# Two of 52 edge groups summed on the chip by one-hots instead of being scattered to DRAM

## The diff under test

The third pair (groups 4 and 5) is no longer ranked and scattered. Its hidden rows stay on the chip in `dense`. In a round of kind "dense", one for each of the 25 buckets, all 16 tiles of the pair are compared by VectorE with that bucket's nodes (`firsts` holds 25 times the column number, `dense_at` the edge's `src` minus the bucket's number) and summed by TensorE. The other 25 pairs form phases of 8, 8, 5, 3 and 1. The node terms become rounds of kinds "h", "z" and "check", in the same two PSUM banks as the sums, with VectorE taking the results; the bias of "h" is a 65th row of the weights instead of a second matmul. Rounds are queued by a budget of tiles a group (20, or 28 before group 18), which a round may now overrun. `sums` starts at zero and every round adds to it. The scatter has no bounds check: a slot that is too large is clamped to a spare row behind the slots. The output is stored in two parts by partitions.

```diff
-    PAIRS = [8, 8, 5, 3, 2]
+    DENSE_PAIRS = [2]
+    DENSE_GROUPS = [2 * i + v for i in DENSE_PAIRS for v in (0, 1)]
+    DK = 2 * K
+    SCATTER_PAIRS = [i for i in range(NP) if i not in DENSE_PAIRS]
+    SCATTER_GROUPS = [2 * i + v for i in SCATTER_PAIRS for v in (0, 1)]
+    PAIRS = [8, 8, 5, 3, 1]
     NPH = len(PAIRS)
     STARTS = [sum(PAIRS[:ph]) for ph in range(NPH + 1)]
-    assert STARTS[-1] == NP
+    assert STARTS[-1] == len(SCATTER_PAIRS)
+    FIRST_GROUP = [2 * SCATTER_PAIRS[STARTS[ph]] for ph in range(NPH)] + [NG]
...
     def expected(ph):
-        edges = min(E_REAL, STARTS[ph + 1] * 2 * GE) - STARTS[ph] * 2 * GE
+        edges = sum(min(E_REAL, (i + 1) * 2 * GE) - i * 2 * GE for i in SCATTER_PAIRS[STARTS[ph]:STARTS[ph + 1]])
         return edges / NB
 
     C = [math.ceil((expected(ph) + 4 * math.sqrt(expected(ph))) / 128) for ph in range(NPH)]
...
+    def matmuls(v):
+        kind, ph, b0, m = v
+        return m * C[ph] if kind == "sum" else DK if kind == "dense" else 2 * m
+
+    ROUNDS_FROM, DENSE_TO = 7, 32
+    A_GROUP, A_DENSE_GROUP = 20, 28
+    rounds = []
     after = [[] for _ in range(NG)]
-    waiting = list(range(NT0))
-    for g in range(NG):
-        tiles = 0
-        while waiting:
-            ph, b0, m = rounds[waiting[0]]
-            if g < 2 * STARTS[ph + 1] + 1 or tiles + m * C[ph] > TILES_A_GROUP:
-                break
-            tiles += m * C[ph]
-            after[g].append(waiting.pop(0))
-    left_over = waiting
+    queues = [[v for v in sum_rounds if v[1] < NPH - 1], dense_rounds, node_rounds]
+    for g in range(ROUNDS_FROM, NG):
+        room = A_DENSE_GROUP if g < FIRST_GROUP[1] else A_GROUP
+        for queue in queues:
+            while queue and room > 0:
+                kind, ph = queue[0][:2]
+                if kind == "sum" and g < FIRST_GROUP[ph + 1] + 1:
+                    break
+                if kind == "dense" and g <= 2 * DENSE_PAIRS[ph] + 2:
+                    break
+                room -= matmuls(queue[0])
+                after[g].append(len(rounds))
+                rounds.append(queue.pop(0))
+    assert not queues[1] and not queues[2]
+    left_over = list(range(len(rounds), len(rounds) + len(queues[0])))
+    rounds += queues[0] + tail_rounds
+    NT0 = len(rounds) - len(tail_rounds)
+    sum_no = {r: n for n, r in enumerate(r for r, v in enumerate(rounds) if v[0] == "sum")}
+    round_of = {n: r for r, n in sum_no.items()}
+    hot_no = {r: n for n, r in enumerate(r for r, v in enumerate(rounds) if v[0] in ("sum", "dense"))}
+    first_round = [min(r for r, v in enumerate(rounds) if v[0] == "sum" and v[1] == ph) for ph in range(NPH)]
+
...
+    def last_touch(r):
+        kind, ph, b0, m = rounds[r]
+        return max([q for q in range(r) if rounds[q][0] in ("sum", "dense") and rounds[q][2] < b0 + m and b0 < rounds[q][2] + rounds[q][3]],
+                   default=None)
 
...
+            count(firsts[:], [[NB, BN]], 0, 0)
             count(marks[:], [[1, BN]], 1, 0).then_inc(S["const"], 1)
...
-                u = g % PB
-                if g == 2 * PAIRS_BEFORE_CLEAR:
+            for n, g in enumerate(SCATTER_GROUPS):
+                u = n % PB
+                if n == 2 * PAIRS_BEFORE_CLEAR:
                     pool.wait_ge(s_fill[0], 16 * len(CLEAR_PIECES))
-                if g and g % 2 == 0 and g // 2 in STARTS:
-                    pool.wait_ge(s_fill[STARTS.index(g // 2)], 16 * len(CLEAR_PIECES))
-                pool.wait_ge(S["pos"], g + 1)
+                if n and n % 2 == 0 and n // 2 in STARTS:
+                    pool.wait_ge(s_fill[STARTS.index(n // 2)], 16 * len(CLEAR_PIECES))
+                pool.wait_ge(S["pos"], n + 1)
                 pool.wait_ge(S["rl"], g + 1)
                 for k in range(K):
                     pool.indirect_dma_start(out=slots_dram[:, :], out_offset=bass.IndirectOffsetOnAxis(ap=pos_i[:, u, k:k + 1], axis=0),
-                                            in_=pay[:, u, k, :], in_offset=None, bounds_check=SLOTS - 1, oob_is_err=False
-                                            ).then_inc(s_sc[u], 16)
+                                            in_=pay[:, u, k, :], in_offset=None, bounds_check=None).then_inc(s_sc[u], 16)
 
             pool.wait_ge(S["flag"], 1)
             is_bad = pool.value_load(flag[0:1, 0:1], min_val=0, max_val=1)
...
-            def ranks_a(i):
+            def ranks_a(j):
+                i = SCATTER_PAIRS[j]
                 q = srcq[:, 2 * i:2 * i + 2, :].rearrange("p g k -> p (g k)")
                 link(V.tensor_tensor(eq[:], q.unsqueeze(1).to_broadcast((128, NQ, PK)), by_bucket(bucket_row[:]), ALU.is_equal))
                 link(V.tensor_tensor_scan(incl[:].rearrange(flat), restart[:].rearrange(flat), eq[:].rearrange(flat), 0.0, ALU.mult, ALU.add))
-                if i:
-                    dve.wait_ge(S["rkd"], i)
+                if j:
+                    dve.wait_ge(S["rkd"], j)
                 V.tensor_copy(rowcnt[:], incl[:, :, PK - 1]).then_inc(S["rc"], 1)
 
-            def ranks_b(i):
-                dve.wait_ge(S["rk"], i + 1)
+            def ranks_b(j):
+                i = SCATTER_PAIRS[j]
+                dve.wait_ge(S["rk"], j + 1)
                 V.tensor_tensor(slot_t[:], incl[:], by_bucket(RANK), ALU.add).then_inc(S["rs"], 1)
-                dve.wait_ge(S["rs"], i + 1)
+                dve.wait_ge(S["rs"], j + 1)
                 link(V.tensor_tensor(slot_t[:], slot_t[:], eq[:], ALU.mult))
                 link(V.tensor_reduce(pos[:, 0, :], slot_t[:].rearrange("p b k -> p k b"), axis=AX.X, op=ALU.add))
                 link(V.tensor_tensor(pos[:, 1, :], pos[:, 0, :], limit[:, 2 * i:2 * i + 2, :].rearrange("p g k -> p (g k)"), ALU.is_gt))
                 link(V.scalar_tensor_tensor(pos[:, 2, :], pos[:, 1, :], BIG, pos[:, 0, :], ALU.mult, ALU.add))
-                for g in (2 * i, 2 * i + 1):
-                    u = g % PB
-                    if g >= PB:
-                        dve.wait_ge(s_sc[u], scatters_of(u, g))
-                    V.tensor_copy(pay[:, u, :, MARK], mark[:, g, :])
-                    V.tensor_copy(pos_i[:, u, :], pos[:, 2, (g % 2) * K:(g % 2 + 1) * K]).then_inc(S["pos"], 1)
+                for v in (0, 1):
+                    n = 2 * j + v
+                    u = n % PB
+                    if n >= PB:
+                        dve.wait_ge(s_sc[u], scatters_of(u, n))
+                    V.tensor_copy(pay[:, u, :, MARK], mark[:, 2 * i + v, :])
+                    if n == 0:
+                        dve.wait_ge(S["beyond"], 1)
+                    V.tensor_tensor(pos_i[:, u, :], pos[:, 2, v * K:(v + 1) * K], beyond[:, u, :], ALU.min).then_inc(S["pos"], 1)
+
+            def dense_places(e):
+                i = DENSE_PAIRS[e]
+                for v in (0, 1):
+                    V.tensor_copy(dense[:, 2 * e + v, :, MARK], mark[:, 2 * i + v, :]).then_inc(S["dm"], 1)
+                V.tensor_tensor(dense_at[:, e, :, :], src_in[:, 2 * i:2 * i + 2, :].rearrange("p g k -> p (g k)").unsqueeze(1).to_broadcast((128, NB, DK)),
+                                bucket_row[:, 0:NB].unsqueeze(2).to_broadcast((128, NB, DK)), ALU.subtract).then_inc(S["dr"], 1)
...
             def hots(r):
-                ph, b0, m = rounds[r]
-                n = m * C[ph]
-                dve.wait_ge(s_rows[r % RR], loads_of_ring(r))
+                kind, ph, b0, m = rounds[r]
+                if kind not in ("sum", "dense"):
+                    return
                 if r >= 2:
                     dve.wait_ge(S["ag"], r - 1)
-                for t in range(n):
-                    last = V.tensor_scalar(oh2[:, r % 2, t, :], marks[:], rows[:, r % RR, t, MARK:SW], None, ALU.is_equal)
+                if kind == "sum":
+                    dve.wait_ge(s_rows[sum_no[r] % RR], loads_of_ring(r))
+                    for t in range(m * C[ph]):
+                        last = V.tensor_scalar(oh2[:, r % 2, t, :], marks[:], rows[:, sum_no[r] % RR, t, MARK:SW], None, ALU.is_equal)
+                else:
+                    dve.wait_ge(S["dr"], ph + 1)
+                    for t in range(DK):
+                        last = V.tensor_scalar(oh2[:, r % 2, t, :], firsts[:], dense_at[:, ph, b0, t:t + 1], None, ALU.is_equal)
                 last.then_inc(S["oh2"], 1)
 
             def summed(r):
-                ph, b0, m = rounds[r]
+                kind, ph, b0, m = rounds[r]
                 return bank[0:BN, 4 + r % 2, 0:m * SW].rearrange("p (v w) -> p v w", w=SW)
 
             def take(r):
-                ph, b0, m = rounds[r]
+                kind, ph, b0, m = rounds[r]
                 dve.wait_ge(S["ag"], r + 1)
-                if ph == 0:
-                    V.tensor_copy(sums[:, b0:b0 + m, :], summed(r)).then_inc(S["tk"], 1)
+                if kind in ("sum", "dense"):
+                    if last_touch(r) is None:
+                        dve.wait_ge(S["sz"], 1)
+                    else:
```

(181 more changed lines are left out.)

74 lines of the change are left out of this document (27 added, 47 removed).

## The program it belongs to

```python
h   = relu(layernorm(x))                              # 3125 x 64
msg = relu(concat([h[dst], edge_attr]) @ W1a.T + b1a) # 53125 x 128
msg = msg @ W1b.T + b1b
agg = segment_sum(msg, src, 3125) / max(counts, 1)
z   = relu(concat([h, agg]) @ W2a.T + b2a) @ W2b.T + b2b
out = x + concat([z, h]) @ Wr.T + br
```

## Baseline

| | before |
|---|---|
| median time of 3 runs | 610.68 us |
| profiled execution, its own time | 607.88 us |
| its span in the trace | 606.2 us |
| TensorE matmul busy | 403.8 us (67%) |
| TensorE weight load busy | 357.5 us (59%) |
| VectorE busy | 351.5 us (58%) |
| ScalarE busy | 105.2 us (17%) |
| GpSimd busy | 420.6 us (69%) |
| DMA moved | 116.79 MB |

### One profiled run, no edit

The page is one execution under the profiler, slowest core; times in us unless marked ns, Lnnn a source line. Parts: engine busy times, 40 slices in busy tenths (PEclk is TensorE's granted clock), DMA queues, the critical chain, the costliest instruction groups (busy, mean ns, idle before and its releaser), DMA issues.

```text
span 606.2 us, 8332 instructions
## 1 busy us (share of the span) xinstructions
PE 403.8 (67%) x2606; PEld 357.5 (59%) x2606; DVE 351.5 (58%) x1241; ACT 105.2 (17%) x152; POOL 420.6 (69%) x442
## 2 busy tenths in 40 slices
PE   5567999998401887388573018876768296776585
PEld 4456786766401777387563017775767286775574
DVE  7468345426103786577561038749568476885595
ACT  2233222122200122121131001121212111100022
POOL 2777777777777777777777777777777777777000
PEclk9857876677755799888787558898969787999699
DMA  8974754434117879959471179999759847494621
GB/s 202 356 204 142 236 151 142 153 106 128 59 59 209 259 246 271 307 160 288 131 205 60 56 214 301 288 276 304 234 180 276 248 141 257 120 295 140 188 62 51
DMA packets 54903, 116.79 MB, mean 193 GB/s; under 512 B 9747, under 2 KB 31228, under 8 KB 54857
## 3 DMA queue, kind: packets, MB, share of 16 engines
q1 hardware_dynamic: 41545, 85.61, 46.7%
q0 software_dynamic: 13312, 30.63, 16.2%
HBM read 68.66 MB, written 47.60 MB: 192 GB/s over the span
## 4 chain that ended last, share of the span: by engine, by line
POOL 39%; PE 17%; issue 16%; DMA 11%; DVE 10%; SPq 3%; ACT 2%; POOLq 1%; DVEq 0%; ACTq 0%
POOL slots_dram L377 39%; PE bank L873 11%; DMA rows<-slots_dram 5%; DVE oh L489 5%; DMA slots_dram<-pay,pos_i 4%; PE bank L857 3%; DMA dstb<-in_dst 2%; PE bank L823 2%; POOLq L377 1%; PE bank L962 1%; DVE pos L463 1%; ACT pay L728 1%; SPq L285 1%; SPq L240 1%; SPq L288 1%
## 5 line engine op out<-in xcount | busy, mean ns | idle before, releaser
L377 POOL DMA_INDIRECT slots_dram<-pay,pos_i x416 | 416.3, 1001 | 138.6 <-issue 123.0
L873 PE MATMUL bank<-rows,oh 128*125 128x129 f32 x1050 | 152.7, 311 | 163.3 <-DVE oh L489 163.3
L873 PEld LDWEIGHTS bank<-rows,oh 128*125 128x125 f32 x1050 | 144.8, 221 | 169.1 <-DVE oh L489 169.0
L489 DVE TENSOR_SCALAR oh<-marks,rows 128x125 f32<-128x125 f32 x525 | 108.9, 298 | 79.3 <-DMA rows<-slots_dram 79.2
L857 PE MATMUL bank<-pw,eo 128*128 128x128 f32 x832 | 125.9, 313 | 0.2 <-DVE eo L479 0.2
L857 PEld LDWEIGHTS bank<-pw,eo 128*128 128x128 f32 x832 | 115.3, 222 | 10.5 <-issue 10.5
L720 ACT COPY pw<-bank 64x512 f32<-64x512 f32 x52 | 30.1, 579 | 280.3 <-PE bank L823 280.0
L728 ACT ACTIVATE pay<-bank 128x1024 f32<-128x1024 f32 x52 | 53.2, 1024 | 112.7 <-PE bank L857 85.7
L823 PE MATMUL bank<-we_in,hT 65*64 65x128 f32 x416 | 69.2, 320 | 1.3 <-ACT pw L720 0.8
L479 DVE TENSOR_SCALAR eo<-dstb,lane 64x256 f32<-64x256 int32 x208 | 66.7, 385 | 4.2 <-DMA dstb<-in_dst 4.2
L823 PEld LDWEIGHTS bank<-we_in,hT 65*64 65x64 f32 x416 | 54.8, 162 | 12.5 <-issue 8.8
(11 more groups left out here) (128 smaller groups left out, 209.6 us busy)
## 6 DMA issues: line engine op xcount, KB each, us to landing
rows<-slots_dram SPq DMA_DIRECT2D x32, 864.0 KB, 9.4
dstb<-in_dst SPq DMA_DIRECT2D x52, 256.0 KB, 7.2
eo<-in_edges_T SPq DMA_DIRECT2D x52, 256.0 KB, 3.9
slots_dram<-pay,pos_i POOLq DMA_INDIRECT x416
slots_dram<-zeros SPq DMA_DIRECT2D x6, 864.0 KB, 7.7
rows<-slots_dram SPq DMA_DIRECT2D x8, 648.0 KB, 5.8
slots_dram<-zeros SPq DMA_DIRECT2D x6, 756.0 KB, 6.5
rows<-slots_dram SPq DMA_DIRECT2D x10, 432.0 KB, 4.4
```

The lines of the kernel that those rows point to most:

```text
L377: pool.indirect_dma_start(out=slots_dram[:, :], out_offset=bass.IndirectOffsetOnAxis(ap=pos_i[:, u, k:k + 1], axis=0), in_=pay[:, u, k, :] ...
L489: last = V.tensor_scalar(oh2[:, r % 2, t, :], marks[:], rows[:, r % RR, t, MARK:SW], None, ALU.is_equal)
L873: last = T.matmul(bank[0:BN, 4 + r % 2, v * SW:(v + 1) * SW], oh2[:, r % 2, n, :], rows[:, r % RR, n, 0:SW], start=(t == 0), stop=(t == C[ ...
```

## Forecast, written ahead of the run

The prediction took GpSimd's nearly unbroken scatters as the bound: 610.7 - 20.5 (scatters) - 6 (bounds check) - 5 (tail one-hots) + 3 (later fourth phase) + 4 (front falling back) = about 586 us, range 573 to 600.

## Measured

Slower: a run takes 7.8% more time than it did.

The changed kernel takes 658.27 us (median of 10 runs, 654.21 to 661.7) against 609.97 us before (608.41 to 612.17): a ratio of 1.0784, interval 1.075 to 1.0817. It is slower by 48 us, where the forecast had it about 24 us faster. The profiled execution took 654.98 us, its span is 653.3 us.

The account below looks back on a forecast made before the run.

Parts of the forecast that it names:

- 22.5 us were forecast: End of the last scatter: 20.5 us from scatters removed and 6 us from the bounds check, less 4 us charged.
- 16 scatters fewer, 20.5 us: GpSimd's scatters: 16 taken out at 1.28 us each save 20.5 us, if the other engines keep GpSimd fed.
- The bounds check, 6 us: Beside each scatter: if the 29 ns move belongs to the check, 400 are 11.6 us; half counted, 6 us.
- VectorE needs 11 us a group: Dense rounds: 32 one-hots at 0.21 us plus 4.2 us of other work, against GpSimd's 10.2 us a group.
- the front falls back by 10 to 15 us: Dense stage: over some twelve groups the engines feeding GpSimd lose 10 to 15 us of their lead.
- charge 4 us: Dense stage: loss left after the buffers hide most of the front's falling back, 4 us added.
- a lead of two to four groups: Before the dense stage: the front ran ahead of GpSimd as far as the four buffers allow, two to four groups.
- The strongest way to the other side: Dense rounds: TensorE at low clock, about 20 us a group, GpSimd starved eleven groups, near 650 us; slower overall 0.06.
- The tail, 2 us less: After the last scatter: 5 us saved on one-hots, about 3 us given back for fourth-phase rounds left to the end.
- 5 us fewer one-hots: Tail on VectorE, which paces it: one-hots halve, 25 fewer at 0.21 us, saving 5 us.
- 3 us given back: Tail: fourth phase summed one pair later, six rounds instead of three left; VectorE idled 9.35 us there; about 3 us lost.

## Review

### Why the prediction was wrong

The prediction said that GpSimd, which scatters, would stay the limit and the kernel would drop from 610.7 to 586 us. It took 658.3 us. **The main cause: the change queues two rounds of sums behind each group's hidden rows, and TensorE works its queue in order, so the hidden rows of a pair's second group came too late for GpSimd; and TensorE, which then stood still for 4.3 us a pair, did the next rounds in part at its lower clock.** A "dense" round sums a bucket of the pair kept on the chip; a phase round sums rows loaded back from DRAM. A pair took 27.2 us (dense rounds) or 24.0 us (phase rounds) to come round, against some 20.2 us of GpSimd's own work on it, and GpSimd waited 78.6 us for hidden rows instead of 13.8 us. With only TensorE's order changed, hidden rows of both groups ahead of the rounds, the same work took 597.4 us and GpSimd's waits were 17.9 us. That is still 11 us more than the forecast: the last scatter ended 14.9 us earlier than before, where 22.5 us were forecast, and the tail behind it was 4 us longer, not 2 us shorter.

Point by point:

- *16 scatters fewer, 20.5 us.* Right in itself: GpSimd's busy time in scatters fell from 416.3 to 396.9 us. But its idle time before them rose from 138.6 to 200.3 us, so the last scatter ended at 603.0 us and not at 560.1 us.
- *The bounds check, 6 us, half the time of a 29 ns move beside each scatter.* About right in size, not in the reason. The move is gone, yet the gap of 0.30 us between scatters is the same; the scatter itself takes 0.958 us instead of 0.974 us in the median, and 400 x 0.016 = 6.4 us. The mean, which holds the slow scatters too, fell only from 1.001 to 0.992 us, 3.4 us over 400.
- *VectorE needs 11 us a group, so the front falls back by 10 to 15 us and the buffers hide most of it; charge 4 us.* This is the step that failed: against the 4 us charged, GpSimd's waits for hidden rows grew by 64.8 us. It failed in three ways.
  - It added VectorE's busy times and took the sum for the period of the loop. Two groups would be 22 us, and VectorE was indeed busy for 20.5 us of a pair; but the loop took 27.2 us. VectorE works through all of the pair's ranks and window one-hots before its first round's one-hots, TensorE has nothing to do for 4.3 us meanwhile, and then VectorE waits 3.2 us twice to take a sum. Busy shares said nothing of that. With the better order the loop did take 22.0 us.
  - It counted on a lead of two to four groups. The removed groups are the fifth and sixth, and taking 20 us of work from GpSimd there brings it 20 us closer to the front: it already waited 4.5 us for the seventh group's hidden rows, at 63.9 us, before any dense round had run.
  - It left out that the new queue lets a group overrun its budget of 20 tiles, so that phase rounds too go two to a group, not one. With no pair summed on the chip and only the rest of the change in place the kernel took 641.6 us, 33 us more than before. With the dense rounds cut to one tile of 16 it took 627.5 us. Neither part explains the loss alone, and both go through the same order of TensorE's queue: 24 us of GpSimd's waits fell in the dense stage (120 to 203 us) and 39 us behind it.
- *The strongest way to the other side, TensorE at its low clock, near 650 us.* It priced a group of the dense stage at some 20 us, so a pair at 40, with GpSimd starved for eleven groups. The time came out there partly by luck: a pair took 27.2 us, and 39 us of the waiting came behind the dense stage. The clock was not low throughout: after 4.28 us without work the granted clock was 0.74 over the next 9.85 us, a mix of 1.2 and 2.4 GHz, and then 1.00. The Trainium skill, in "TensorE: Matmul & The Clock Gate", section "HAM oscillation — how this bites in real kernels", describes a loop in which TensorE waits between its groups of matmuls and so starts each group at the lower rate; this trace agrees, 9.85 us for 64 instructions behind the wait and 7.1 us for the next 64. With that wait filled by matmuls that nobody uses, order unchanged, the kernel took 626.8 us, 31 us less, with a granted clock of 1.00 from 60 to 230 us (0.90 without). The better order reaches 597.4 us, 29 us less again, with less TensorE work than the filled gap. So about half of what the order gives goes with the clock and the other half with the place of the hidden rows; these are single runs, and the better order at the lower clock was not tried.
- *The tail, 2 us less: 5 us fewer one-hots, 3 us given back because six rounds of the fourth phase instead of three are left for the end.* It became 4 us longer (46.1 to 50.3 us). VectorE's part from the first one-hots to the last output did shrink, from 35.8 to 29.6 us. But it began 10.1 us after the last scatter, not 4.9 us. Six rounds were left, as forecast, but the three do not fit the kernel before: there all nine of the phase, and two of the third, stood behind the last group. TensorE was done with them 4.4 us before the last scatter ended all the same, since two pairs are scattered behind that phase there. Now it is one pair, and the first of the nine rounds got its rows only 14 us before the last scatter ended. And from the last output's sum to the end of the span 10.6 us passed instead of 5.4 us. The output now leaves in six stores instead of three; whether that is the reason was not tried.

Holding the phase rounds to one a group did not cure the loss: the kernel still took 647.3 us, since node rounds then stood beside them. GpSimd stopped waiting only where at most one round stood between the hidden rows. And the better order is no gain in itself: the kernel before with it took 608.96 us against 609.06 us, ratio 0.9991 (0.9969 to 1.0012).

### What to carry to other kernels

When one engine is fed by a loop through two others that take turns, compare the time it needs for one unit of work with the time from one start of the loop to the next, not with the sum of busy times; waits for each other and the clock behind a wait belong to it. Put into an in-order queue first what the limiting engine waits for, and background work behind it. Work taken from the limiting engine also takes away the lead of those that feed it: here it waited 4.5 us for the very next group.

### What the runs showed of the hardware

- 4.24 us of matmuls a pair whose result nobody reads, put where TensorE stood still for 4.28 us, made the kernel 31 us faster (658.3 to 626.8 us). TensorE's granted clock was 1.00, its level of 2.4 GHz, from 60 to 230 us (0.90 without them), and the two rounds behind them took 7.32 us instead of 9.85 us.
- The median scatter without a bounds check is 16 ns shorter (0.958 against 0.974 us), and the 29 ns move that goes with the check cost nothing that shows: the gap between scatters is 0.30 us with it and without.
